# Keys prepared per batch, first queries in token halves, and repeated slots written by ScalarE

## The diff under test

Constants and context arrive in parts: first what batch 0 needs, and the other inputs wait for the first part of x and of the row weights. ScalarE makes the bf16 identity and mask. GpSimd scales, rotates and packs the keys batch by batch. For batch 0 VectorE forms the first eight heads' queries in token halves, and ScalarE repeats the slots of keys and queries; for later batches ScalarE does `pack` in place of VectorE, by broadcast copies. The second token half is turned into another bank and evacuated by VectorE. Statistics of later batches move between the first pieces, `qn` has two buffers, and the keys of batches 1 to 3 are turned during the batch ahead. Before the first turn TensorE runs 28 matmuls of the identity, whose results aren't read.

```diff
             for b in range(B):
                 sp.dma_start(x_sb[:, 2 * b:2 * b + 2, :], x_v[:, 2 * b:2 * b + 2, :]).then_inc(s[f"d_x{b}"], 16)
                 if b == 0:
-                    sp.dma_start(cst_sb[:, 0:C_RCOSQ], cst[:, 0:C_RCOSQ]).then_inc(s["d_cst"], 16)
+                    sp.dma_start(cst_sb[:, C_MASK + P:C_RCOSQ], cst[:, C_MASK + P:C_RCOSQ]).then_inc(s["d_cst"], 16)
+                    sp.dma_start(cst_sb[:, C_ID:C_ID + P], cst[:, C_ID:C_ID + P]).then_inc(s["d_ident"], 16)
+                    sp.wait_ge(s["d_x0"], 16)
+                    sp.wait_ge(s["d_rows"], 16)
...
+            def keys(b):
...
+                pool.tensor_tensor(both(kf), kv, WKC[:, :, :], ALU.mult)
+                pool.tensor_tensor(heads(kf2)[:, :, 0:8], kc[:, :, 8:16], sines[:, :, 0:8], ALU.mult)
+                link(pool.tensor_tensor(heads(kf2)[:, :, 8:16], kc[:, :, 0:8], sines[:, :, 8:16], ALU.mult))
+                link(pool.tensor_tensor(kf, kf, kf2, ALU.add))
+                pool.wait_ge(s["k_scale"], 1 if b == 0 else 2)
+                link(pool.tensor_tensor(both(kr), both(kf), small[:, k_scale(b):k_scale(b) + 2].unsqueeze(2).to_broadcast([P, 2, 64]), ALU.mult))
+                part = kpack[:, 8 * b:8 * (b + 1), :, :]
+                for m in range(3):
+                    ins = pool.tensor_copy(part[:, :, m, :], heads(kr))
...
+            q_tables(0)
+            pool.wait_ge(s["wtab_ready"], 6)
+            pool.wait_ge(s["d_ctx"], 16)
+            keys(0)
+            q_tables(1)
...
-            prep(0, 0)
             prep(0, 1)
...
             prep(1, 0)
+            keys(1)
             prep(1, 1)
+            keys(2)
             prep(2, 0)
             prep(2, 1)
+            keys(3)
...
-            act.dma_start(ctx_sb[:, :, :], ctx_v).then_inc(s["d_ctx"], 16)
-            act.dma_start(rows_sb[:, :], rows.to_broadcast([P, R_END])).then_inc(s["d_rows"], 16)
+            act.dma_start(rows_sb[:, 0:R_BO], rows[:, 0:R_BO].to_broadcast([P, R_BO])).then_inc(s["d_rows"], 16)
+            act.dma_start(ctx_sb[:, 0:2, :], ctx_v[:, 0:2, :]).then_inc(s["d_ctx"], 16)
...
+            def pack(b, X):
+
+                act.wait_ge(s["q_parts"], 2 * b + X + 1)
+                v = qpack[:, X, :, :, :, :].rearrange("p t h s d -> p (t h) s d")
+                for m, (a, e) in enumerate(((1, 3), (4, 6), (7, 8))):
+                    ins = act.activation(v[:, :, a:e, :], v[:, :, 3 * m:3 * m + 1, :].to_broadcast([P, 16, e - a, XD]), ACT.Copy)
+                ins.then_inc(s["qpack_ready"], 1)
...
+            q_slots(0, 0)
+            k_slots(0)
+            k_slots(1)
+            k_slots(2)
             q_evac(0, 0, 0)
-            q_evac(0, 0, 1)
+            q_slots(0, 1)
...
-            norm_q(0)
-
-            link(dve.tensor_tensor(kr, ctx_sb[:, :, :], SM(34, 8).unsqueeze(2).to_broadcast([P, NT, 64]), ALU.mult))
...
-            def pack(b, X):
-
-                dve.wait_ge(s["q_parts"], 2 * b + X + 1)
-                v = qpack[:, X, :, :, :, :].rearrange("p t h s d -> p (t h) s d")
-                dve.tensor_copy(v[:, :, 1, :], v[:, :, 0, :])
-                dve.tensor_copy(v[:, :, 2, :], v[:, :, 0, :])
-                dve.tensor_copy(v[:, :, 4, :], v[:, :, 3, :])
-                dve.tensor_copy(v[:, :, 5, :], v[:, :, 3, :])
-                dve.tensor_copy(v[:, :, 7, :], v[:, :, 6, :]).then_inc(s["qpack_ready"], 1)
...
-            k_out(0)
-            pack(0, 0)
-            stats(2, NT)
-            k_out(1)
...
-            k_out(2)
-            rsqrt_step(SM(124, 6), SM(56, 6), SM(130, 6), 6)
-            k_out(3)
-
+            norm_q(0)
+            dve.wait_ge(s["qn_ready"], 1)
+            for t in range(2):
+                if t == 1:
+                    k_out(0)
...
+            dve.wait_ge(s["q_first_pe"], 1)
+            dve.tensor_copy(qT[:, 0, 1, :, :].rearrange("p h n -> p (h n)"), first_q[:, :]).then_inc(s["q_first"], 1)
...
                 if p == 0:
-                    rsqrt_step(SM(124, 6), SM(56, 6), SM(130, 6), 6)
+                    stats(2, 4)
...
+                if p == 3:
+                    stats(4, NT)
+                if p == 4:
+                    dve.wait_ge(s["ssk_done"], NT)
...
-                if k == 6 and b + 1 < B:
-                    pack(b + 1, 0)
-                if k == 11 and b + 1 < B:
-                    pack(b + 1, 1)
...
+            for _ in range(28):
+                pe.matmul(bank[6][:, :].rearrange("p (a n) -> p a n", a=4), ident_bf, ident_bf.unsqueeze(1).to_broadcast([P, 4, P]), start=True, stop=True)
+            q_turn(0, 0, 0)
             k_turn(0)
-            q_turn(0, 0, 0)
-            k_turn(1)
             q_turn(0, 0, 1)
-            k_turn(2)
-            k_turn(3)
             for p in range(NPX + VLAG):
                 b, k = divmod(p, XP)
                 if p < NPX:
                     x_scores(p)
-                    if k in (3, 4):
-                        q_turn(b, 1, k - 3)
+                    if second_q_at(b, k) in (0, 1):
+                        q_turn(b, 1, second_q_at(b, k))
+                    if next_k_at(b, k):
+                        k_turn(b + 1)
```

More of the change, by code:

```diff
@@ L142, in build_kernel @@
         WKS = sb("WKS", [P, 2, 64])
[L143 to L147, removed]
+        k_room = sb("k_room", [P, 3, P])
+        kf, kf2, kr = k_room[:, 0, :], k_room[:, 1, :], k_room[:, 2, :]
+        squares = nh[:, 0, 0:64]
         hT = sm[:, :, :].rearrange("p a n -> p (a n)")[:, 0:512].rearrange("p (k n) -> p k n", k=KT)
@@ L186, in prob_slot @@
             return probs[:, 3 * (m % 2) + z, :]
-        M6, M7 = [("Q", 0, 0, 0), ("Q", 0, 0, 1)], [("K", b) for b in range(B)]
+        M6, M7 = [("Q", 0, 0, 0)], [("K", 0), ("K", 1), ("K", 2)]
         for b in range(B):
@@ L196, in build_kernel, with k_scale, second_q_at, next_k_at @@
         NPX = XP * B
+        def k_scale(b):
+            return 34 if b == 0 else 58 + 2 * b
+        def second_q_at(b, k):
+            return k - (4 if b == 0 else 3)
+        def next_k_at(b, k):
+            return b + 1 < B and k == (10 if b == 0 else 7)
         def steps(eng, step, peeled=1):
@@ L331, in _, with q_tables @@
                 pool.tensor_tensor(wks[:, :, 8:16], w[:, :, 0:8], sn[:, :, 8:16], ALU.mult).then_inc(s["wtab_ready"], 1)
-            for X in range(2):
+            def q_tables(X):
                 for t in range(2):
@@ L339, in _ @@
                     pool.tensor_tensor(ws[:, :, 0:8], w[:, :, 8:16], sn[:, :, 0:8], ALU.mult)
-                    last = pool.tensor_tensor(ws[:, :, 8:16], w[:, :, 0:8], sn[:, :, 8:16], ALU.mult)
-            link(last)
+                    pool.tensor_tensor(ws[:, :, 8:16], w[:, :, 0:8], sn[:, :, 8:16], ALU.mult).then_inc(s["q_table"], 1)
+                pool.wait_ge(s["q_table"], 2 * X + 2)
             def prep(b, X):
-                if X == 0:
+                if X == 0 or b == 0:
                     pool.wait_ge(s["qn_ready"], b + 1)
-                if b:
+                if (b, X) == (1, 0):
+                    pool.wait_ge(s["m6_pe"], m6["Q", 0, 0, 0] + 1)
+                    pool.wait_ge(s["q_first_pe"], 1)
+                elif b:
                     pool.wait_ge(s["m6_pe"], m6["Q", b - 1, X, 1] + 1)
-                qv = qn[:, :, X * P:(X + 1) * P]
+                qv = qn[:, b % 2, :, X * P:(X + 1) * P]
                 q4 = qv.rearrange("p t (h d) -> p t h d", d=XD)
@@ L367, in prep @@
                 pool.wait_ge(s["q_parts"], 2 * b + X + 1)
+            def keys(b):
+                both = lambda room: room.rearrange("p (t n) -> p t n", t=2)
+                kv = ctx_sb[:, 2 * b:2 * b + 2, :]
+                heads = lambda room: room.rearrange("p (n d) -> p n d", d=XD)
+                sines = WKS[:, :, :].rearrange("p t (g d) -> p (t g) d", d=XD)
+                kc = kv.rearrange("p t (g d) -> p (t g) d", d=XD)
+                pool.tensor_tensor(both(kf), kv, WKC[:, :, :], ALU.mult)
[7 more added lines that the diff above has]
+                    ins = pool.tensor_copy(part[:, :, m, :], heads(kr))
+                    if b == 0:
+                        ins.then_inc(s["k0_part"], 1)
+                        pool.wait_ge(s["k0_part"], m + 1)
+                    else:
+                        link(ins)
+                    if m < 2:
+                        link(pool.tensor_tensor(heads(kr), heads(kr), part[:, :, m, :], ALU.subtract))
+                if b == 0:
+                    return
+                pool.tensor_copy(part[:, :, 3:6, :], part[:, :, 0:3, :])
+                pool.tensor_copy(part[:, :, 6:8, :], part[:, :, 0:2, :]).then_inc(s["kpack_ready"], 1)
+                pool.wait_ge(s["kpack_ready"], b)
+            q_tables(0)
[3 more added lines that the diff above has]
+            q_tables(1)
             def low_qk(c, p):
@@ L514, in _, with square @@
         def _(act):
-            act.dma_start(ctx_sb[:, :, :], ctx_v).then_inc(s["d_ctx"], 16)
```

(151 more changed lines are left out.)

38 lines of the change are left out of this document (17 added, 21 removed).

## The computation

```python
def xattn(q, k, v, q_norm_w, k_norm_w, w_out):      # q = layernorm(x), k = v = ctx_512
    q = _rms_norm(q, q_norm_w)
    k = _rms_norm(k, k_norm_w)
    q = q.reshape(B, T, 16, 16).transpose(0, 2, 1, 3)
    k = k.reshape(B, T, 4, 16).transpose(0, 2, 1, 3)
    v = v.reshape(B, T, 4, 16).transpose(0, 2, 1, 3)
    q = q * cos + _rotate_half(q) * sin
    k = k * cos + _rotate_half(k) * sin
    scores = jnp.einsum('bgnqd,bgkd->bgnqk', q.reshape(B, 4, 4, T, 16), k) * scale
    attn = jax.nn.softmax(jnp.where(causal, scores, -1e30), axis=-1)
    out = jnp.einsum('bgnqk,bgkd->bgnqd', attn, v)
    return out.transpose(...).reshape(B, T, D) @ w_out.T

x = x + tanh(g_xattn) * xattn(_layernorm(x), ctx_512, ctx_512, ...)
x = x + tanh(g_ffn) * ffn(_layernorm(x), ...)       # self attention, then top-2 of 4 experts
```

## Baseline

| | before |
|---|---|
| time, median of 3 runs | 474.4 us |
| the profiled execution's own time | 474.46 us |
| its span in the trace | 472.7 us |
| TensorE busy | 414.6 us (88%) |
| VectorE busy | 383.1 us (81%) |
| ScalarE busy | 273.8 us (58%) |
| GpSimd busy | 286.1 us (61%) |
| TensorE busy from 7.00 to 19.00 us | 0.07 us |
| TensorE busy from 19.00 to 29.60 us | 5.62 us |
| granted TensorE clock, whole span | 0.982 |

### Profiler output for the unedited kernel

The page is one execution under the profiler, slowest core; times in us unless marked ns, Lnnn a source line. Parts: engine busy times, 40 slices in busy tenths (PEclk is TensorE's granted clock), DMA queues, the critical chain, the costliest instruction groups (busy, mean ns, idle before and its releaser), DMA issues.

```text
span 472.7 us, 10263 instructions
## 1 busy us (share of the span) xinstructions
PE 414.6 (88%) x3135; PEld 360.4 (76%) x3150; DVE 383.1 (81%) x1185; ACT 273.8 (58%) x617; POOL 286.1 (61%) x385
## 2 busy tenths in 40 slices
PE   0179997979898899999999999999999996678994
PEld 0067885767686799899899899898998985667894
DVE  5885769686779988798897788888888868767997
ACT  2026654545333766857677676677677678175440
POOL 5947627902289667677587587687677544163551
PEclk9999999989999999999999999999999998799998
DMA  8200000200235695685675865855955664000011
GB/s 282 55 1 3 2 1 3 85 5 3 46 67 110 140 199 118 155 189 113 163 155 110 200 144 110 190 128 112 224 120 109 148 81 96 11 0 2 0 46 44
DMA packets 71347, 44.53 MB, mean 94 GB/s; under 512 B 57360, under 2 KB 59536, under 8 KB 71312
## 3 DMA queue, kind: packets, MB, share of 16 engines
q1 hardware_dynamic: 67392, 35.42, 35.5%
q10 hardware_dynamic: 3920, 8.69, 6.1%
HBM read 13.68 MB, written 1.05 MB: 31 GB/s over the span
## 4 chain that ended last, share of the span: by engine, by line
PE 62%; DVE 20%; POOL 7%; issue 5%; DMA 3%; ACT 2%; SPq 0%; ACTq 0%; POOLq 0%; DVEq 0%
PE bank L1272 34%; PE bank L1387 5%; PE bank L1340 5%; DVE yacc L1127 3%; PE bank L1339 2%; PE bank L1388 2%; DVE yacc L1136 2%; POOL room L435 2%; PE bank L1212 2%; PE bank L1253 2%; DVE nxm L902 2%; PE bank L1190 2%; DMA rows_sb<-in_rows 1%; PE bank L1169 1%; PE bank L1213 1%
## 5 line engine op out<-in xcount | busy, mean ns | idle before, releaser
L631 ACT ACTIVATE probs<-turned 128x768 uint16<-128x768 uint16 x64 | 69.0, 1079 | 20.8 <-DMA turned<-halves 19.4
L639 ACT ACTIVATE probs<-sm,nm 128x128 f32<-128x128 f32 (+1 forms) x128 | 56.9, 445 | 40.9 <-DVE nm L1013 40.6
L1272 PE MATMUL bank<-hH,qk_parts 128*128 128x512 f32 x240 | 75.4, 395 | 0.0
L447 POOL COPY halves<-probs 128x768 uint16<-128x768 uint16 x64 | 52.8, 824 | 33.7 <-DVE probs L1059 33.7
L435 POOL TENSOR_TENSOR room<-room,qk_room 128x512 f32<-128x512 f32 x32 | 41.3, 1293 | 34.5 <-DMA qk_room<-qk_room 29.5
L1272 PE MATMUL bank<-hL,qk_parts 128*128 128x512 f32 x120 | 57.7, 481 | 0.9 <-DVE room L930 0.9
L1272 PEld LDWEIGHTS bank<-hH,qk_parts 128*128 128x128 f32 x240 | 45.2, 188 | 9.5
L930 DVE SCALAR_TENSOR_TENSOR room<-bank,qk_bias,cst_sb 128x512 f32<-128x512 f32 x64 | 47.4, 741 | 0.0
L1272 PE MATMUL bank<-woH,o_parts 128*128 128x256 f32 x256 | 47.3, 283 | 0.0
L1272 PE MATMUL bank<-woL,o_parts 128*128 128x256 f32 x128 | 38.8, 303 | 8.3 <-DVE o_parts L1001 2.7
L435 POOL TENSOR_TENSOR room<-room,q_room 128x512 f32<-128x512 f32 x32 | 41.2, 1288 | 5.6 <-DMA q_room<-q_room 5.5
(11 more groups left out here) (216 smaller groups left out, 1267.8 us busy)
## 6 DMA issues: line engine op xcount, KB each, us to landing
qk_room<-qk_room SPq DMA_DIRECT2D x64, 128.0 KB, 2.4
q_room<-q_room SPq DMA_DIRECT2D x64, 128.0 KB, 2.4
stg<-in_wqkv ACTq DMA_DIRECT2D x6, 768.0 KB, 5.5
stge<-in_we ACTq DMA_DIRECT2D x7, 256.0 KB, 3.1
stg<-in_wqkv SPq DMA_DIRECT2D x2, 768.0 KB, 6.3
stgo<-in_wo ACTq DMA_DIRECT2D x6, 256.0 KB, 3.4
x_sb<-in_x SPq DMA_DIRECT2D x4, 256.0 KB, 6.1
turned<-halves SPq DMA_TRANSPOSE x64, 2.9
```

The source lines that it names most:

```text
L447: pool.tensor_copy(halves[:, j % 2, :, :], PR[:, j % 2, 0:384].bitcast(U16).rearrange("p (n h) -> p h n", h=2)).then_inc(s["b_split"], 1)
L631: act.activation(PTs[:, 1 - q, 0:384].bitcast(U16).rearrange("p (n h) -> p h n", h=2), turned[:, (j - 3) % 4, :, :].rearrange("p (h c) n - ...
L639: ins = act.activation(PR[:, q, a:e], sm[:, q, a:e], ACT.Exp, bias=nm[:, q, t:t + 1], scale=-1.0, accum_out=rs[:, q, t:t + 1])
L1272: ins = pe.matmul(outp, l, r, start=(m == 0), stop=(m == n - 1))
```

## Forecast, written ahead of the run

The prediction took a serial preparation to bound the kernel, the second score piece being reduced only at 31.96 us. Minus 11, plus 1, minus 2 gave 474.4 - 12 = 462.4 us; it predicted 462 us, range 456 to 469.

## Timing with the edit

New time over old: 0.9961, so close to no change.

The changed kernel takes 471.95 us (median of 20 runs) against 474.56 us for the kernel before (20 runs, one disturbed run of 1056.45 us left out of the comparison). The ratio of the times is 0.9961 with a 95% interval of 0.9943 to 0.9979 (the two medians alone would give 0.9945): 0.4% faster, clear of noise, and far from the 462 us of the forecast. The time lies above the range of 456 to 469 us.

A forecast was written before the change was run, and what follows sets the result against it.

The forecast's parts named there:

- plus 1 us for this moved work: Between the first reductions: later batches' statistics give back perhaps 1 us, some 1 us a piece added where TensorE needs 1.8.
- A head start of 11 us at the second piece, at 21 us: In the beginning: second query half turned by 20 us, second score piece reduced at about 21 us instead of 31.96, minus 11.
- 2 us for the copies that leave VectorE: From 63 to 87 us, where VectorE is busy 19.69 of 24: removing its pack copies takes off 2 us.
- ScalarE's copies cost little: In later batches' packs: ScalarE's three copies cost about 0.6 us each, and it is busy only half of that time.
- The later stages just shift: The later stages of the kernel only move in time; no term of the sum is given for them.

## Review

### Why the prediction was wrong

The main cause of the measured outcome: the head start of the rebuilt beginning is spent in full within the cross attention, so that all of the net gain comes from the slot copies that left VectorE. With the copies that repeat the query slots of batches 1 to 3 alone moved from VectorE to ScalarE in the old kernel the ratio to that kernel was 0.9967 (0.9938 to 0.9996), that of the whole change being 0.9961; with the rebuilt beginning and these copies back on VectorE it was 1.0025 (1.0006 to 1.0044), with no gain left of a second piece that came 6.8 us sooner. What spends the greater part of the head start is the small work on statistics and reciprocal roots of later batches, which VectorE now does between the row-maximum reductions of the first pieces.

The step of the prediction that failed is its plus 1 us for this moved work: 7.37 us were given back, 5.46 us of them between the second and the seventh of the 48 score pieces. Six Newton steps (refinements of the reciprocal roots) left out of that stretch made it 2.90 us shorter at nearly the same granted clock (1.00 against 0.96); that the rest of the 5.46 us is the other small work is read from VectorE's timeline, and only in part tested (0.47 us with batch 1's statistics moved away).

The sum from the traces, from the row-maximum reduction of the second piece (piece 1) to that of the last one (piece 47): 82.64 us before, 78.75 us with the copies moved (minus 3.89), 86.12 us with the beginning rebuilt as well (plus 7.37). The head start at the second piece is 7.26 us. So 7.26 + 3.89 - 7.37 = 3.78 us, the lead at the last piece.

- **A head start of 11 us at the second piece, at 21 us.** It was 7.26 us, at 24.70 us. This term was too large by 3.7 us. The first query half was ready at 13.8 us, as forecast (13). The second half was not turned by 20 us: VectorE took it up only behind the key copy, at 16.50 us, and its last part was cast at 20.36 us, then came ScalarE's copy and the turn until 22.1 us. Its casts took 0.36 us each against 0.25 us in the first half, its subtractions 0.78 against 0.54 us; why is open. The second reduction stood behind the statistics of batch 1 as well, 1.66 us after the first. Moving these statistics into the 2 us for which VectorE waited for the key turn brought it to 0.82 us.
- **The moved statistics give back perhaps 1 us, since 1 us a piece is added where TensorE needs 1.8.** This is the step that failed worst: 7.37 us were given back in all, 5.46 us of them between the second and the seventh piece (11.23 us against 5.77 us). The 1.8 us a piece is near the pace later on (1.9 us from piece 12 to 47 of the old kernel), when values and turned scores run too; here the old kernel's pace was 1.15 us a piece, so that nothing hid the added work. And VectorE had 10.60 us of work in the 11.23 us, 2.1 us a piece, more than 1.8 us too, against 4.60 us in the old kernel's 5.77. With six Newton steps left out the stretch took 8.33 us. The old kernel did nearly all of the same statistics before its first piece; 2.0 us of it, from 23.14 us, ran while TensorE was turning queries and keys until 25.2 us.
- **The low clock as part of it** was not in the forecast, and the trace after invites it: after its 28 warming matmuls and two turns TensorE stands idle from 15.8 to 21.1 us, and the granted clock is 0.50 (1.2 GHz) from 20 to 33 us. With this gap filled by 22 more matmuls the clock stayed at 1.00 until 34 us and pieces 1 to 6 took the same 11.23 us. It cost nothing there. The two turns right behind the warming matmuls took 0.61 and 0.62 us, the third one, after the gap, 1.03 us, as the old kernel's did; what the warming matmuls bring to the time was not tested.
- **Key turns.** The forecast left out that the keys of batches 1 to 3, turned in the old kernel before its first piece, now come back in the stretch where TensorE is full. Against the old kernel with ScalarE's copies, the changed one loses 0.63 us between pieces 6 and 12, 0.63 us from 18 to 24 and 1.39 us from 30 to 36, nothing from 12 to 18 and 24 to 30, and wins back 0.73 us from 36 to 47. The lossy stretches are those with the key turn of the next batch and its copy (0.45 and 0.68 us at batch 2). That they are the cause was not tested apart.
- **2 us for the copies that leave VectorE.** The direction and the owner were right; it was 3.89 us, 3.25 us of it between pieces 35 and 36 (4.92 us before, 1.67 us with the copies moved), where two copies had taken 1.31 us each instead of 0.21 us, each beside an operation of GpSimd of 1.28 or 1.29 us that ended with it; in the changed kernel these copies are not on VectorE any more. The forecast took 2 us from one copy's mean of 0.60 us, without saying where the copies stand between two reductions. That GpSimd's operation holds up the copy was not tested by a run.
- **ScalarE's copies cost little.** They took 1.44 us for three. One set does stand in TensorE's way: at piece 9 the turn of the next batch waits for it, and the distance to piece 10 is 3.53 us in place of 1.78 us. But the old kernel had the like wait three pieces earlier, for GpSimd's parts and VectorE's copies (3.54 us from piece 6 to 7, against 1.22 us after).
- **The later stages just shift.** They did: from piece 47 to the end of the span it is 358.1 us before and 358.5 us after. In the traces of the other kernels it is 357.8 to 360.6 us, so a difference of 2 us in the total time of one execution can come from there.

The chain of waits after, at the wait for ScalarE's copies (start us, us, what):

```profile
38.53 0.03 ACT probs L636
38.56 0.47 issue
39.03 1.45 ACT q_room L643 x3
```

The exponential and the three copies for the next batch stand one behind the other in ScalarE's order, while TensorE waits to turn them.

The Trainium skill, in "Perfetto Trace Analysis", Optimizing Scalar/DVE Operations, says that work which either engine can do may be worth moving to ScalarE when VectorE is saturated. The traces agree for this case: the move alone made the stretch of the 48 pieces 3.89 us shorter, though TensorE is the busier engine over most of it. VectorE was near saturation where the gain arose, 3.93 of the 4.00 us from 92 to 96 us.

### What to carry to other kernels

In a loop that is filled by several engines, a first item that comes earlier is worth only what the slowest engine of the next items lets through: before crediting a shorter beginning, list what was done in the waiting time of the old beginning and price it where it now stands, against the pace of the very pieces it stands between. Follow a loop item by item through both traces; equal distances over most of the loop show the two or three places where a lead is lost or won. And put small preparatory work into the waits that are left (here 2 us while VectorE waited for a turn), not between two reductions that release TensorE.

### What the runs showed of the hardware

The granted clock of the kernel before reads 1.00 from the start, yet the chain has its eight turns at 28.84 us take 1.03 us and its 128-column score matmuls up to 30.5 us start 0.11 us apart; from 32.8 us on the same ones start 0.06 us apart. In this trace the column thus does not show the low clock ahead of its first change of level. The Trainium skill, in "TensorE: Matmul & The Clock Gate", Wait — 56ns, not 53.3ns?, gives 106.7 ns between starts of 128-column matmuls at 1.2 GHz and 55.6 ns at 2.4 GHz: both distances are seen here, and by them TensorE was at 1.2 GHz in the old beginning too.

The kernels' distances from piece to piece repeat to 0.01 us over long stretches in different kernels and executions (pieces 12 to 18 take 9.00 or 9.01 us in the changed kernel, in the one without the Newton steps, in the one with the statistics moved, and in the old kernel with ScalarE's copies), so that an edit whose effect within this loop is 0.5 us can be read from one trace each, where the intervals of the times overlap. That holds for this loop at an equal granted clock: where the clock fell to 1.2 GHz for 3.4 us, pieces 6 to 12 took 12.17 us in place of 11.16 us.
